# One softmax step per batch, a fused bias and maximum, and a later value product in a graph attention kernel

### What does this kernel compute?

```python
h = jnp.maximum(_layernorm(x, axis=-1), 0.0)
q, k, v = (split_heads(h @ W.T) for W in (Wq, Wk, Wv))
a = jnp.einsum('bhnd,bhmd->bhnm', q, k) * D ** (-0.5) + (adj + adj)[:, None]
row_nonzero = jnp.any(a != 0, axis=-1, keepdims=True)
a = jnp.where(row_nonzero, a, -jnp.inf)
p = jax.nn.softmax(a, axis=-1)
p = jnp.where(jnp.isnan(p), 0.0, p)
o = jnp.einsum('bhnm,bhmd->bhnd', p, v)
return x + o.transpose(0, 2, 1, 3).reshape(B, N, D) @ Wo.T
```

### Which lines change?

The softmax of batch t+1 (bias, maxima, exponentials, reciprocals, normalisation, transposition) lies wholly in step t. Bias and maximum are one operation per head, which writes the negated biased scores and accumulates their minimum, the exponential's bias. GpSimd multiplies adj by 2/SCALE. The value product and the output rows are those of batch t-2; the value product stands directly before the scores, which are one group of 32 matmuls. x has a ring of four places, the transposes of h use the bank of v, and the last five batches have an order of their own.

```diff
-DRAIN = 3
+DRAIN = 2
+RING = 4
-        xs = sb("xs", [P, 2, BODY, D])
+        xs = sb("xs", [P, RING, BODY, D])
-        bank_t = bank_b[:].rearrange("p (c n) -> p c n", c=KC)
+        bank_t = bank_c[:].rearrange("p (c n) -> p c n", c=KC)
...
             def step(t, _):                       # TensorE
-                scores(b, range(KC // 2)); qk_chunk(b, 0, bank_a); transposed_output(t - 1)
-                scores(b, range(KC // 2, KC)); qk_chunk(b, 1, bank_b); output_rows(t - 1)
-                transposes of t + LEAD into bank_t; values of t + 3
+                transposed_output(t - 2); scores(t + 1)
+                pe.wait_ge(hT_low, (t + 4).count(1, 1)); values(t + 2)
+                qk_chunk(t + 3, 0, bank_a); transposes of t + LEAD into bank_t
+                qk_chunk(t + 3, 1, bank_b); output_rows(t - 2)
...
             def step(t, _):                       # ScalarE
-                exponentials(t, (3,)); save_v(t + 2); normalise_last(t)
-                save_qk(t + 3, 0, bank_a); high_oT(t - 1); save_qk(t + 3, 1, bank_b)
-                exponentials(t + 1, (0, 1)); high_hT(t + LEAD); exponentials(t + 1, (2,))
+                high_oT(t - 2); exponentials(t + 1, (0, 1)); save_v(t + 2)
+                exponentials(t + 1, (2,)); save_qk(t + 3, 0, bank_a)
+                exponentials(t + 1, (3,)); high_hT(t + LEAD)
+                normalise_last(t + 1); save_qk(t + 3, 1, bank_b)
...
-                    nc.vector.scalar_tensor_tensor(
-                        out=a[:, KC * r:KC * r + KC, :], in0=quad[r][:], scalar=SCALE,
-                        in1=adj2[:, b.parity:b.parity + 1, :].to_broadcast([P, KC, N]),
-                        op0=ALU.mult, op1=ALU.add).then_inc(biased, 1)
-                nc.vector.tensor_reduce(negmax[:, b.parity, heads], a[:, heads, :], AX.X, ALU.max,
-                                        negate=True).then_inc(max_done, 1)
+            def biased_max(b, groups):
+                for r in groups:
+                    for c in range(KC):
+                        i = KC * r + c
+                        last = nc.vector.tensor_tensor_reduce(
+                            out=a[:, i, :], in0=quad[r][:, c, :], in1=adj2[:, b.parity, :], scale=-SCALE,
+                            scalar=3.0e38, op0=ALU.add, op1=ALU.min, accum_out=negmax[:, b.parity, i:i + 1])
+                    last.then_inc(biased, 1)
...
             def step(t, halves):                  # VectorE
-                turn_blocks(t, 0); reciprocals(t, 1); live_rows_only(t, 1); statistics(t + LEAD)
-                turn_blocks(t, 1); aggregate(t + LEAD); low_oT(t - 1); norm_rows(t + LEAD)
-                biased_max(t + 1, 0); biased_max(t + 1, 1); live_first_half(t + 1)
-                residual(t - 1); low_hT(t + LEAD)
+                low_hT(t + 4); statistics(t + LEAD); residual(t - 3); aggregate(t + LEAD)
+                bias_inputs(t + 1); low_oT(t - 2); biased_max(t + 1, (0, 1)); norm_rows(t + LEAD)
+                row_absmax(t + 1, 0); biased_max(t + 1, (2,))
+                reciprocals(t + 1, 0); live_rows_only(t + 1, 0); biased_max(t + 1, (3,))
+                row_absmax(t + 1, 1); turn_blocks(t + 1, 0)
+                reciprocals(t + 1, 1); live_rows_only(t + 1, 1); turn_blocks(t + 1, 1)
...
             def step(t, _):                       # GpSimd
-                normalise(t, (2,)); rstd of t + LEAD; double_adj(t + 2); normalise(t + 1, (0, 1))
+                rstd of t + LEAD; double_adj(t + 2); normalise(t + 1, (0, 1, 2))
```

More of the change, by code:

```diff
@@ L102, in preln_graph_attention @@
     MOVED = 16 * len(MOVES)
-    FIRST, LAST = 1, B // BODY - 2
+    FIRST, LAST = 2, B // BODY - 2
     ctx = ExitStack()
@@ L150, in preln_graph_attention @@
         ident = sb("ident", [P, P])
-        consts = sb("consts", [P, 2])
+        consts = sb("consts", [P, 3])
         stage = [pr[:].rearrange("p h n -> p (h n)"), a[:].rearrange("p h n -> p (h n)"),
@@ L163, in preln_graph_attention @@
         bank_o = ctx.enter_context(nc.psum_tensor("bank_o", [P, KC, N], F32))
-        bank_t = bank_b[:].rearrange("p (c n) -> p c n", c=KC)
-        pT_banks = [bank_t, bank_c[:].rearrange("p (c n) -> p c n", c=KC)]
+        bank_t = bank_c[:].rearrange("p (c n) -> p c n", c=KC)
+        pT_banks = [bank_b[:].rearrange("p (c n) -> p c n", c=KC), bank_t]
         w_in = [sem(f"w_in{i}") for i in range(4)]
@@ L197, in preln_graph_attention @@
         biased = sem("biased")
-        max_done = sem("max_done")
         abs_done = sem("abs_done")
@@ L216, in x_ring, with steps @@
         def x_ring(b, halves):
-            return xs[:, halves[b.ahead % 2], b.place, :]
-        def steps(eng, step, drain, first=-LEAD, output_weight=None, uses_x_ring=False):
+            return xs[:, halves[b.ahead % RING], b.place, :]
+        def steps(eng, step, tail, first=-LEAD, output_weight=None, uses_x_ring=False):
             for n in range(first, BODY * FIRST):
@@ L225, in steps @@
                     output_weight(3)
-                step(Batch(0, n), (0, 1))
+                step(Batch(0, n), range(RING))
             with eng.Fori(FIRST, LAST, 1) as g:
-                halves = (eng.snap(g % 2), eng.snap(1 - g % 2)) if uses_x_ring else None
+                halves = [eng.snap((g + i) % RING) for i in range(RING)] if uses_x_ring else None
                 for s in range(BODY):
                     step(Batch(g, s), halves)
[L231 to L234, removed]
+            for n in range(BODY * LAST, B - 3):
+                step(Batch(0, n), range(RING))
+            tail()
         @block.sync
@@ L240, in load_weight, with load_x @@
                              src.rearrange("(c p) n -> p c n", p=P)).then_inc(w_in[i], 16)
-            def load_x(b, halves=(0, 1)):
+            def load_x(b, halves=range(RING)):
                 sp.dma_start(x_ring(b, halves), x_of[b.group, b.place]).then_inc(x_in[b.place], 16)
@@ L276, in step @@
                     if (t - 2).within(B):
-                        sp.wait_ge(oT_ready, (t - 1).count(1))
+                        sp.wait_ge(scores_ready, t.count(1, 2))
                     for i, j in MOVES:
@@ L281, in step @@
                                      ).then_inc(blocks_moved[t.parity], 16)
-                u = t - 1
+                u = t - 3
+                b = t + 2 * BODY
                 if u.within(B):
                     store(u)
-                    b = u + 2 * BODY
-                    if b.within(B):
-                        load_x(b, halves)
+                elif t.within(B):
+                    sp.wait_ge(stats_done, (b - BODY).count(1, 1))
+                if t.within(B) and b.within(B):
+                    load_x(b, halves)
                 b = t + (BODY + 2)
@@ L292, in step, with tail @@
                     load_adj(b)
[L294 to L299, removed]
+            def tail():
+                step(Batch(0, B - 3), range(RING))
+                for n in range(B - 5, B):
+                    store(Batch(0, n))
+            steps(sp, step, tail, uses_x_ring=True)
             sp.wait_ge(out_done[0], 16 * (B // 2))
@@ L312, in product3, with scores @@
                 return last
[L314 to L320, removed]
+            def scores(b):
+                pe.wait_ge(qk_saved, b.of_pair.count(2, 4))
+                if (b - 1).within(B):
                     pe.wait_ge(biased, b.count(4))
                 tok = slice(b.parity * N, b.parity * N + N)
-                for c in chunks:
+                for c in range(KC):
                     for r in range(R):
@@ L328, in scores @@
                                          qk[rows, b.pair_parity, c, 1, tok], start=True, stop=True)
-                if KC - 1 in chunks:
-                    last.then_inc(scores_ready, 1)
+                last.then_inc(scores_ready, 1)
             def qk_chunk(b, half, bank):
@@ L343, in qk_chunk, with values @@
                 last.then_inc(qk_ready, 1)
+            def values(b):
+                hi, lo = h_hi[b.pair_parity], h_lo[b.pair_parity]
+                tok = slice(b.parity * N, b.parity * N + N)
+                product3(bank_c[:], lambda k: hi[:, k, tok], lambda k: lo[:, k, tok],
+                         lambda k: w_hi[2][:, k, :], lambda k: w_lo[2][:, k, :]).then_inc(v_ready, 1)
             def transposed_output(u):
@@ L364, in step @@
             def step(t, _):
[L365 to L379, removed]
+                u = t - 2
                 if u.within(B):
@@ L383, in step @@
                 if b.within(B):
-                    scores(b, range(KC // 2, KC))
+                    scores(b)
+                b = t + 2
+                if b.within(B):
+                    if not (b - 1).within(B):
+                        pe.wait_ge(w_low, 3)
+                    if (t + 4).within(B):
+                        pe.wait_ge(hT_low, (t + 4).count(1, 1))
+                    else:
+                        pe.wait_ge(v_saved, b.count(1))
+                    values(b)
```

(233 more changed lines are left out.)

2 lines of the change are left out of this document (removed).

### What did one profiled run look like?

How to read it: one execution, slowest core, us unless ns; L and a number is a source line. 1 busy time by engine, 2 the same in 40 slices (tenths; PEclk the granted TensorE clock), 3 DMA queues, 4 the chain that set the end, 5 groups by cost and what they waited for, 6 DMA issues and landing times.

```text
span 1922.6 us, 52786 instructions
## 1 busy us (share of the span) xinstructions
PE 1863.3 (97%) x17968; PEld 1608.2 (84%) x17968; DVE 1687.0 (88%) x2564; ACT 1326.9 (69%) x5259; POOL 537.0 (28%) x776
## 2 busy tenths in 40 slices
PE   7899999999999999999999999999999999999996
PEld 6788888888888888888888888888888888888885
DVE  5889988988988899889889889988898998899885
ACT  4666776776677677667767766776776677677665
POOL 1232222233222223323222332322232232223221
PEclk9999999999999999999999999999999999999998
DMA  4344443444444344444434434443443444344431
GB/s 140 81 117 112 111 118 108 111 116 110 111 112 117 108 112 115 110 112 111 117 108 111 115 111 112 112 116 108 112 115 110 112 112 116 109 111 116 111 93 39
DMA packets 153439, 211.32 MB, mean 110 GB/s; under 512 B 38208, under 2 KB 54592, under 8 KB 153408
## 3 DMA queue, kind: packets, MB, share of 16 engines
q1 hardware_dynamic: 153408, 210.92, 39.7%
HBM read 46.14 MB, written 33.55 MB: 41 GB/s over the span
## 4 chain that ended last, share of the span: by engine, by line
PE 38%; DVE 38%; issue 15%; ACT 5%; POOL 1%; DVEq 1%; DMA 1%; SPq 0%; POOLq 0%
DVE a L667 13%; PE bank_a L309 7%; DVE negmax L674 7%; PE bank_a L311 6%; PE bank_a L310 6%; PE bank_o L356 5%; DVE absmax L679 5%; DVE y L625 3%; DVE blocks L654 3%; DVE h_lo L611 3%; PE quad L327 2%; ACT pr L521 2%; ACT o_hi L515 2%; PE bank_b L309 2%; PE bank_b L311 2%
## 5 line engine op out<-in xcount | busy, mean ns | idle before, releaser
L489 ACT ACTIVATE pr<-a,negmax 128x128 f32<-128x128 f32 x2048 | 792.9, 390 | 12.7 <-DVE negmax L674 8.3
L790 POOL TENSOR_TENSOR pr<-pr,inv_live 128x512 f32<-128x512 f32 x384 | 394.4, 1041 | 1124.8 <-DVE inv_live L641 1124.8
L654 DVE STREAM_TRANSPOSE blocks<-pr 128x1024 f32<-128x1024 f32 x250 | 310.6, 1242 | 93.1 <-ACT pr L521 92.2
L489 ACT ACTIVATION_READ_ACCUMULATOR pr<-a,negmax 128x1 f32 x2048 | 387.2, 189 | 0.0
L498 ACT COPY qk<-bank_b 128x512 f32<-128x512 f32 x128 | 75.2, 588 | 391.8 <-PE bank_b L311 391.8
L667 DVE SCALAR_TENSOR_TENSOR a<-quad,adj 128x512 f32<-128x512 f32 x512 | 327.3, 680 | 0.1
L674 DVE TENSOR_REDUCE negmax<-a 128x8 f32<-128x1024 f32 x256 | 312.4, 1220 | 8.8
L679 DVE TENSOR_REDUCE absmax<-a 128x8 f32<-128x1024 f32 x256 | 309.8, 1210 | 0.3 <-issue 0.3
L309 PE MATMUL bank_c<-w_hi_v,h_hi 128*128 128x512 f32 x512 | 212.4, 415 | 0.0
L521 ACT ACTIVATE pr<-pr,inv_live 128x128 f32<-128x128 f32 x512 | 164.1, 391 | 69.1 <-DVE inv_live L641 69.1
L309 PE MATMUL bank_a<-w_hi_o,o_hi 128*128 128x512 f32 x512 | 202.4, 395 | 4.6 <-DVE o_lo L618 4.6
(11 more groups left out here) (67 smaller groups left out, 4150.9 us busy)
## 6 DMA issues: line engine op xcount, KB each, us to landing
prT<-blocks SPq DMA_DIRECT2D x2000, 64.0 KB, 2.0
xs<-in_x SPq DMA_DIRECT2D x128, 256.0 KB, 2.8
out<-y SPq DMA_DIRECT2D x128, 256.0 KB, 2.1
adjs<-in_adj SPq DMA_DIRECT2D x128, 64.0 KB, 2.4
pr<-in_L_gnn_Wq SPq DMA_DIRECT2D x1, 1024.0 KB, 7.0
a<-in_L_gnn_Wk SPq DMA_DIRECT2D x1, 1024.0 KB, 9.3
blocks<-in_L_gnn_Wv SPq DMA_DIRECT2D x1, 1024.0 KB, 11.4
prT<-in_L_gnn_Wo SPq DMA_DIRECT2D x1, 1024.0 KB, 9.4
```

The costliest lines, as they stand in the source:

```text
L489: last = nc.scalar.activation(pr[:, i, :], a[:, i, :], ACT.Exp, bias=negmax[:, b.parity, i:i + 1], scale=1.0, accum_out=sums[:, b.parity, ...
L654: nc.vector.transpose(blocks[b.parity][:, :, heads, :].rearrange("p j h q -> p h j q"), pr[:, heads, :].rearrange("p h (j m) -> p h j m", ...
L790: nc.gpsimd.tensor_tensor(pr[:, heads, :], pr[:, heads, :], inv_live[:, b.parity, heads].unsqueeze(2).to_broadcast([P, KC, N]), ALU.mult). ...
```

### What were the times without the change?

| quantity | value |
|---|---|
| median of 3 runs | 1928.33 us (1926.46 to 1930.55) |
| span of the profiled execution | 1922.6 us |
| TensorE busy (PE) | 1863.3 us, 97% |
| VectorE busy (DVE) | 1687.0 us, 88% |
| ScalarE busy (ACT) | 1326.9 us, 69% |
| GpSimd busy (POOL) | 537.0 us, 28% |
| from 600 to 1200 us, busy | TensorE 592.14, VectorE 538.34, ScalarE 421.78, GpSimd 171.71 us |

### What happened to the run time?

The kernel after takes 1856.81 us (1856.36 to 1861.02), the kernel before 1927.39 us (1923.98 to 1930.55, with the run beside it).

The account below looks back on a forecast made before the run. TensorE was taken to set the pace at 14.63 us a batch, VectorE close behind at 13.1 us. Savings of 0.2 + 0.1 = 0.3 us a batch, 38 us over 127 batches, less a few us at the end, gave 1896 us, range 1872 to 1980.

Parts of the forecast that it names:

- The direction and the limits: Whole kernel: faster with chance 0.54, same 0.10, slower 0.36; TensorE limits at 14.63 us a batch, VectorE reaches 13.9 us.
- The wait for the low half of h: TensorE idles 0.41 us every second batch; VectorE's earlier write and a later request remove it, about 0.2 us a batch.
- the scores run as one group: On TensorE, one group of 32 scores instead of two of 16 saves one restart of long products, 0.1 us a batch.
- The fused operation: On VectorE, bias and maximum become sixteen operations of 0.26 us, 4.2 us instead of 4.9 us, 0.7 us saved.
- the way to be slower that was named: Accumulating operation on VectorE costs 0.33 instead of 0.26 us: loop 15.0 us, kernel about 1975 us.
- VectorE's wait for ScalarE before the second transposition of the probabilities: On VectorE, transposition directly behind the reciprocal that releases its normalisation: wait grows from 0.82 to some 1.5 us.
- The later value product and the softmax in one step: The value product's two batches of delay keep block moves off the path, costing a few us at the end.

### Why was the prediction wrong?

**The direction and the limits: right.** The forecast took TensorE for the limit and VectorE for a close second. After the change TensorE is busy 600.00 of 600 us.

**The main cause.** A batch got shorter by 0.55 us on TensorE, from 14.62 to 14.07 us, and 127 batches make 70 us of the 70.6 us. Three parts, put into the kernel before one after the other, show where this comes from. With bias and maximum in one operation the batch takes 14.43 us (1899.8 us in all). With four exponentials moved on ScalarE as well, ahead of its copy of the second of the two q and k halves that a step computes, it takes 14.38 us (1888.73 us), and TensorE shows no wait any more for the low half of h (the low part of the normalised input, which VectorE writes). With the 32 scores in one group instead of two it takes 14.00 us (1843.06 us): this is the largest part, 0.38 us a batch, 46 us. The kernel after has all three in an order of its own and stands at 14.07 us. So the 0.55 us are 0.24 us for the wait and 0.38 us for the group, less 0.07 us. In the kernel after itself only the fused operation was taken back; that the single group is worth as much there is argued from its trace, where 32 scores take the same 1.10 us.

**The wait for the low half of h: right.** 0.41 us in every second batch, 0.2 us a batch, was to go, because VectorE writes that half at the start of a step instead of its end and TensorE asks for it later. It is gone, 0.24 us a batch with what hung on it. Relief for VectorE is enough for most of it: the fused operation alone, with the write in its old place, took the batch from 14.62 to 14.43 us. The earlier write was tried only with the rest of the new order. With bias and maximum apart in that order TensorE shows no wait for the low half of h either, but one of up to 1.3 us for the copy of v.

**The step that failed: "the scores run as one group", sized 0.1 us.** The sum counted only the first long matmul behind a group, which holds the next back 0.1 us longer. A group has a price of its own: sixteen scores take 0.66 us, 32 take 1.10 us, and there is a gap of 0.10 us ahead of it. A separate group costs 0.88 us and sixteen matmuls joined to another one 0.44 us; the step got shorter by 0.38 us. The 0.06 us between 0.44 and 0.38 us stay unexplained. With 0.38 for 0.1 us the forecast of 1896 us would have been 1896 - 0.28 x 127 = 1860 us. The trace of the kernel before held this price:
```profile
985.53 0.40 PE L311 MATMUL bank_c<-w_hi_v,h_lo 128*128 128x512 f32 x1
985.86 0.73 PE L327 MATMUL quad<-qk 32*128 32x128 f32 x16
986.51 0.39 PE L309 MATMUL bank_a<-h_hi,w_hi_q 128*128 128x256 f32 x1
986.74 0.28 PE L310 MATMUL bank_a<-h_lo,w_hi_q 128*128 128x256 f32 x1
986.86 0.28 PE L311 MATMUL bank_a<-h_hi,w_lo_q 128*128 128x256 f32 x1
```
The group begins 0.33 us behind a product instead of 0.23 us, lasts 0.65 us, and the matmul behind it holds the next for 0.23 us instead of 0.12 us. Inside it the scores start four at a time, at 985.86, 986.07, 986.18 and 986.30 us. From one four to the next it is 0.11 us, except for the first step and the way out, at 0.21 us each. So by this trace sixteen scores more in the same group cost 4 x 0.11 = 0.44 us, and the separate group 0.10 + 0.65 + 0.11 = 0.86 us: 0.42 us for the prediction's 0.1 us. The Trainium skill, in "TensorEngine Tiling (Array Packing)", under "Key Properties", says that a change of the tiling mode drains TensorE. The trace agrees so far as there are 0.10 us ahead of a group of scores and 0.12 us behind it, but it does not show the change of mode to be the reason: behind the four transposes, which have the same 128x128 tile as the products around them, the first matmul holds the next back for 0.32 us instead of 0.23 us too (from 982.89 to 983.21 us in the kernel before).

**The fused operation: priced too high.** The forecast was 0.26 us for each head's bias and maximum and 0.7 us saved a batch; measured were 0.21 us and 4.9 - 3.4 = 1.5 us. An operation that writes out its accumulator is two instructions, says the Trainium skill in "VectorE: DVE Perf Modes", under "Two Vector instructions with no wait between them". The trace agrees: a read of 82 ns stands behind each of them, but it overlaps with the next operation and adds nothing to 0.21 us. So the way to be slower that was named, 0.33 us for each operation, was not met. It was a real danger: with bias and maximum apart, 1.9 us more of VectorE a batch, the new order took 2014.61 us.

**VectorE's wait for ScalarE before the second transposition of the probabilities: right.** It was to grow from 0.82 to some 1.5 us; 1.42 us came. No working was given for the 1.5 us.

**The later value product and the softmax in one step.** They were said to keep the DMA moves of the transposed blocks off the path. They were not needed for the gain: the kernel before, with the fused operation, one group of scores and four exponentials ahead of the copy of the second q and k half, took 1843.06 us, with ratios of 0.9575 (0.9559 to 0.9591) against 0.9645 (0.9627 to 0.9663). In the kernel after, ScalarE copies v behind the first exponentials, and TensorE's transposes wait for that copy: it ends at 972.93 us, and they start at 973.08 us, 0.22 us behind the matmul before them instead of 0.12 us. TensorE's steps in the kernel after differ: they repeat in fours, over 88 steps from 300 us on, at means of 14.02, 14.00, 14.12 and 14.14 us. In the first two the copy ends at least 0.17 us ahead of the transposes, in the other two only 0.05 and 0.15 us. So the copy of v is the likely reason for the 0.07 us above 14.00 us, though no run moved it. Over 127 batches these are 9 of the 14 us between the two kernels; the rest lies outside the steady part. TensorE's busy time, 600.00 of 600 us in both, does not show the difference. What the later value product and the one-step softmax each do was not tried.

**What the prediction did not see at all.** In the kernel before, one group of scores is of no use without another order of ScalarE. There all exponentials of a batch stand behind ScalarE's copy of the second q and k half, and ScalarE waited 3.1 us for that half. One group of scores put into that order made the kernel 10.6 us slower (1936.75 us), and with the fused operation it still gave nothing (1924.9 us): the scores push back that half by 0.44 us and with it exponentials, reciprocals and the low half of h. With four of the exponentials ahead of the copy the latter kernel took 1843.06 us, which shows this cause there; for the group alone it is argued, from the wait for the low half of h, which rose from 0.41 to 0.8 us. Without the fused operation, that order of ScalarE was not tried. The kernel after has its exponentials ahead of that copy too; this was listed with the change and not priced.

### What carries over to other kernels?

Where TensorE is busy all the time, price a group of small tiled matmuls by the starts within it as well, not by its neighbours alone: what is fixed per group goes with each group that is merged. Before moving work on the busiest engine, follow what stands behind it in the fixed order of the others: here a copy on ScalarE that waited 3 us held back the exponentials behind it, and a move that delayed it by 0.44 us undid a gain of 0.19 us a batch. Test such parts alone and together, since here two parts of a gain gave -26 and +11 us alone and -1 us together, until a third one was added.

### What did the runs show of the hardware that was not expected?

The fused operation on VectorE, 128 columns from PSUM with a minimum accumulated, has a mean of 285 ns and starts every 0.21 us, with a read of 82 ns that hides behind the next one; sixteen of them (3.4 us) were cheaper than four biases of 512 columns and four maxima of 512 columns (5.3 us). TensorE's 32-row matmuls start four at a time, 0.11 us from one four to the next. Sixteen cost 0.66 us and 32 cost 1.10 us, so by these two sizes 0.22 us of a group do not depend on its size.
